# Moving the output projection's VectorE work one slot later, and re-spacing the score units of a fused attention and soft-MoE kernel

**Profiler page.** How to read it: one execution, slowest core, us unless ns; L and a number is a source line. 1 busy time by engine, 2 the same in 40 slices (tenths; PEclk the granted TensorE clock), 3 DMA queues, 4 the chain that set the end, 5 groups by cost and what they waited for, 6 DMA issues and landing times. The chain is left out here.

```text
span 1102.4 us, 19944 instructions
## 1 busy us (share of the span) xinstructions
PE 860.7 (78%) x5652; PEld 352.6 (32%) x5652; DVE 793.4 (72%) x2465; ACT 717.2 (65%) x1016; POOL 739.0 (67%) x1080
## 2 busy tenths in 40 slices
PE   5479988888888888888988898989897952453853
PEld 2122322333333233323332333323232322332742
DVE  6666777878788778878787888888875441535776
ACT  0268767777787687868786878786879841033334
POOL 4888888888888788878887888888883231200232
PEclk8679999999999999999999999999899976577897
DMA  4345344455657455646464545555554429355895
GB/s 108 77 95 97 77 96 87 106 125 106 130 109 142 87 132 108 136 87 141 95 135 89 137 103 130 111 125 116 114 106 97 91 63 276 83 147 181 282 381 214
DMA packets 336806, 141.21 MB, mean 128 GB/s; under 512 B 280528, under 2 KB 332496, under 8 KB 336592
## 3 DMA queue, kind: packets, MB, share of 16 engines
q1 hardware_dynamic: 325936, 130.68, 51.2%
q10 hardware_dynamic: 10784, 9.58, 2.6%
HBM read 43.75 MB, written 29.36 MB: 66 GB/s over the span
## 5 line engine op out<-in xcount | busy, mean ns | idle before, releaser
L594 ACT ACTIVATE res<-score 128x1024 f32<-128x1024 f32 x512 | 490.2, 1027 | 140.3 <-PE score L717 139.8
L481 POOL TENSOR_TENSOR rn<-sums,minus_half 128x32 f32<-128x32 f32 x64 | 367.5, 5742 | 68.8 <-DVE sums L1061 68.8
L734 PE MATMUL coll_ps<-res,vpad 128*32 128x512 f32 x2048 | 273.9, 614 | 1.9 <-DVE coll L1107 1.1
L717 PE MATMUL score<-stack 64*128 64x512 f16 x1024 | 176.3, 397 | 80.3 <-ACT res L594 79.4
L717 PEld LDWEIGHTS score<-stack 64*128 64x128 f16 x1024 | 39.9, 94 | 253.9 <-ACT res L594 199.5
L481 POOL TENSOR_TENSOR xrn<-xss,minus_half 128x1 f32<-128x1 f32 x64 | 42.4, 662 | 108.7 <-DVE xss L1151 108.7
L1420 POOL TENSOR_TENSOR orstd<-ovar,minus_half 128x4 f32<-128x4 f32 x16 | 16.5, 1033 | 115.3 <-DVE ovar L1465 105.6
L760 PE MATMUL f<-wv_hi,zT 128*128 128x272 f16 x256 | 65.2, 316 | 36.6 <-DVE v_raw L1041 34.6
L760 PE MATMUL f<-wqk_hi,zT 128*128 128x512 f16 x256 | 92.0, 401 | 0.0
L1115 DVE TENSOR_TENSOR y<-b,xr 128x256 f32<-128x256 f32 x60 | 25.3, 421 | 75.9 <-PE b L809 75.9
L734 PEld LDWEIGHTS coll_ps<-res,vpad 128*32 128x32 f32 x2048 | 45.2, 109 | 91.0 <-issue 69.4
(11 more groups left out here) (198 smaller groups left out, 1762.6 us busy)
## 6 DMA issues: line engine op xcount, KB each, us to landing
xs<-in_L_attn_x_dram SPq DMA_DIRECT2D x64, 128.0 KB, 3.0
xr<-in_L_attn_x_dram SPq DMA_DIRECT2D x64, 128.0 KB, 2.3
x_scratch<-x SPq DMA_DIRECT2D x64, 128.0 KB, 2.0
combine_scratch<-combT SPq DMA_DIRECT2D x16, 512.0 KB, 3.0
out_dram<-res ACTq DMA_DIRECT2D x16, 512.0 KB, 6.2
slot_out_scratch<-res SPq DMA_DIRECT2D x32, 128.0 KB
coll<-slot_out_scratch SPq DMA_DIRECT2D x16, 256.0 KB, 7.5
logit<-x_scratch SPq DMA_DIRECT2D x6, 512.0 KB, 5.3
```

What stands on the lines that cost most here:

```text
L481: return nc.gpsimd.tensor_tensor(dst, src, minus_half[:, 0:n], ALU.pow)
L594: nc.scalar.activation(res[:, u, 2 * t:2 * t + 2, :], score_ps[t][:, :, :], ACT.Sigmoid, bias=-THRESH * SHARP, scale=SHARP).then_inc(sig_d ...
L717: last = nc.tensor.matmul(score_ps[t][:, odd, :], stack[rows, b % 2, 1, pair, k * P:(k + 1) * P], stack[rows, b % 2, 0, pair, :], start=Tr ...
L734: last = nc.tensor.matmul(coll_ps[32 * q:32 * q + 32, :], vpad[:, b % 2, k, pair, HD * odd:HD * odd + 2 * HD], res[:, 2 * (w // 2) + q // ...
```

**Old kernel.**

| | before |
|---|---|
| median of 3 runs | 1099.75 us (1099.75 to 1103.47) |
| profiled execution | 1104.18 us |
| its span | 1102.4 us, mean granted clock 0.905 |
| PE matmul busy | 860.7 us (78%) |
| VectorE busy | 793.4 us (72%) |
| GpSimd busy | 739.0 us (67%) |
| ScalarE busy | 717.2 us (65%) |

**Task.**

```python
q, k = l2norm(heads(layernorm(x) @ Wq)), l2norm(heads(layernorm(x) @ Wk))   # 16 heads of 16
v = heads(x @ Wv)
resonance = sigmoid((q @ k.T - THRESH) * SHARP)                             # per head 512 x 512
modulation = resonance * gate_q[..., :, None] * gate_k[..., None, :]
x = layernorm(x + (modulation @ v) @ Wo + bo)                               # y, then x1
xn = layernorm(x) * gamma + beta
logits = einsum('bnd,des->bnes', l2norm(xn), l2norm(mu) * scale)
dispatch, combine = softmax(logits, experts), softmax(logits, experts and slots)
slot_in = einsum('bnd,bnes->besd', xn, dispatch)
h = gelu(slot_in @ w1 + b1);  slot_out = h @ w2 + b2
out = layernorm(x + einsum('besd,bnes->bnd', slot_out, combine))
```

**Change tried.** On VectorE, `residual` of a chunk moves from the end of slot c + 4 to the beginning of slot c + 5, where its three steps alternate with the biases and row statistics; `first_norm`, `sum_squares`, `normalise_dispatch` and others change places inside the slot. `wait_holder` gets a second column, so that the two small writes that hold a wait go to different places. On PE the four units of scores are separated by other groups of work, in an order that depends on j. On ScalarE the copy of the transposed logits precedes unit 1 in every slot, and unit 2 follows the copy of the gates or slots.

```diff
--- before.py
+++ after.py
@@ -102,7 +102,7 @@
         gq_col = sb("gq_col", [P, 4])
         gq_hi16 = sb("gq_hi16", [P, 1], F16)
         gate_w = sb("gate_w", [P, 2 * HD], F16)
-        wait_holder = sb("wait_holder", [P, 1])
+        wait_holder = sb("wait_holder", [P, 2])
         mu_norm = sb("mu_norm", [P, 2 * KC])
 
 
@@ -265,9 +265,9 @@
 
             return zT_loaded[c % 2], times(i, 16 * (c // 2 + 1), 16 * LOOP_SLOTS // 2)
 
-        def hold_wait():
-            nc.vector.memset(wait_holder[:], 0.0)
+        def hold_wait(k=0):
+            nc.vector.memset(wait_holder[:, k:k + 1], 0.0)
 
         def heads(ap):
             return ap.rearrange("p (h d) -> p h d", d=HD)
@@ -611,9 +611,6 @@
 
                     if attn:
                         sigmoid(i, s, 0)
-                    if attn and j != 3:
-                        sigmoid(i, s, 1)
                     c = s - 7
                     if chunk_ok(c):
                         b, t = c // TC, c % TC
@@ -624,7 +621,7 @@
                         nc.scalar.activation(logitT[:, b % 2, :, t * P:(t + 1) * P],
                                              logT_bank(c).rearrange("p (k n) -> p k n", n=P), ACT.Copy)\
                             .then_inc(logT_copied, 1)
-                    if attn and j == 3:
+                    if attn:
                         sigmoid(i, s, 1)
                     c = s + 6
                     if chunk_ok(c):
@@ -634,9 +631,6 @@
                             act.wait_ge(sums_ready, per_slot(i, c))
                         nc.scalar.activation(sqg[:, 0:2 * D], qk[:, c % 2, :], ACT.Square).then_inc(squares_ready, 1)
 
-                    if attn:
-                        sigmoid(i, s, 2)
                     b = s // TC
                     if attn and j in (0, 2):
                         half = j // 2
@@ -651,7 +645,8 @@
                         nc.scalar.activation(slotT[:, :, :, bass.ds(per_batch(i, b), 1), :].rearrange("p k e b s -> p k e (b s)"),
                                              f1[:, :].rearrange("p (k e s) -> p k e s", k=KC, s=S), ACT.Copy, scale=1.0 / W_SCALE)\
                             .then_inc(slot_copied, 1)
+                    if attn:
+                        sigmoid(i, s, 2)
                     if attn:
                         sigmoid(i, s, 3)
                     if 0 <= s + 5 < SCALAR_SPLIT:
@@ -866,43 +861,48 @@
                     if s == -3:
                         setup_mu_rows()
 
+                    def project_and_logits():
+                        if chunk_ok(s + 7):
+                            project_v(i, s + 7)
+                        if chunk_ok(s - 6):
+                            logits(i, s - 6)
                     if attn:
                         scores(i, s, 0)
                     if chunk_ok(s - 1):
                         weighted_sum(i, s - 1, 2)
-                    if attn and j != 3:
-                        scores(i, s, 1)
-                    if chunk_ok(s - 1):
                         weighted_sum(i, s - 1, 3)
                     if chunk_ok(s - 6) or chunk_ok(s - 7):
                         transpose_logits(i, s)
-                    if attn and j != 3:
-                        scores(i, s, 2)
-                    if attn and j == 3:
+                    if j == 3:
+                        project_and_logits()
+                    if attn:
                         scores(i, s, 1)
-                    if chunk_ok(s + 7):
-                        project_v(i, s + 7)
-                    if chunk_ok(s - 6):
-                        logits(i, s - 6)
-                    if attn and j == 3:
-                        scores(i, s, 2)
                     if attn and j in (0, 2):
                         gates(i, s)
                     if j == 1 and batch_ok(b - 3):
                         slot_inputs(i, s, b - 3)
+                    if j in (0, 2):
+                        project_and_logits()
+                    if chunk_ok(s + 7) and j == 3:
+                        project_qk(i, s, s + 7)
+                    if attn:
+                        scores(i, s, 2)
+                    if j == 1:
+                        project_and_logits()
                     if attn:
                         weighted_sum(i, s, 0)
+                    if chunk_ok(s + 7) and j in (0, 2):
+                        project_qk(i, s, s + 7)
 
                     if attn:
                         scores(i, s, 3)
-                    if chunk_ok(s + 7) and j != 3:
+                    if chunk_ok(s + 7) and j == 1:
                         project_qk(i, s, s + 7)
                     if attn:
                         weighted_sum(i, s, 1)
-                    if chunk_ok(s + 7) and j == 3:
-                        project_qk(i, s, s + 7)
                     if chunk_ok(s - 4):
                         output_projection(i, s - 4)
 
@@ -1118,7 +1118,7 @@
                         nc.vector.bn_stats(ybn[:, c % 2, :], y[:, c % 2, :]).then_inc(y_step, 1)
                     if step == 2:
                         dve.wait_ge(y_step, per_slot(i, 3 * c + 2, 3))
-                        hold_wait()
+                        hold_wait(1)
                         nc.vector.bn_aggr(ymv[:, c % 2, :], ybn[:, c % 2, :]).then_inc(y_step, 1)
 
                 def first_norm(i, c):
@@ -1210,16 +1210,20 @@
                 def slot(i, s):
                     b, j = s // TC, s % TC
 
+                    if chunk_ok(s + 6):
+                        add_qk_bias(i, s + 6)
+                    if chunk_ok(s - 5):
+                        residual(i, s - 5, 0)
                     if chunk_ok(s + 8):
                         row_stats(i, s + 8)
-                    if chunk_ok(s + 6):
-                        add_qk_bias(i, s + 6)
+                    if chunk_ok(s - 5):
+                        residual(i, s - 5, 1)
                     if chunk_ok(s + 8):
                         row_moments(i, s + 8)
                     if chunk_ok(s + 6):
                         shift_values(i, s + 6)
                     if chunk_ok(s - 5):
-                        first_norm(i, s - 5)
+                        residual(i, s - 5, 2)
                     if s == -8:
                         normalise(i, 0)
                         split_z(i, 0)
@@ -1228,47 +1232,42 @@
                     if s == -6:
                         setup_gate()
                         setup_mu()
                     if j == 2 and batch_ok(b):
                         gate_sums(i, b, 0)
                     if j == 0 and batch_ok(b - 1):
                         gate_sums(i, b - 1, 1)
-                    if j == 3 and batch_ok(b - 2):
-                        normalise_dispatch(i, b - 2)
                     if chunk_ok(s + 4):
                         gate_values(i, s + 4)
+                    if chunk_ok(s - 5):
+                        first_norm(i, s - 5)
+                    if chunk_ok(s + 6):
+                        sum_squares(i, s + 6)
+                    if j == 2 and batch_ok(b - 2):
+                        column_max(i, b - 2)
+                    if chunk_ok(s + 6):
+                        clamp_squares(i, s + 6)
                     if chunk_ok(s + 8) and s > -8:
                         normalise(i, s + 8)
                         split_z(i, s + 8)
-                    if chunk_ok(s + 6):
-                        sum_squares(i, s + 6)
+                    if chunk_ok(s - 5):
+                        second_norm(i, s - 5, 0)
                     if chunk_ok(s - 6):
                         scale_logits(i, s - 6)
-                    if chunk_ok(s + 6):
-                        clamp_squares(i, s + 6)
+                    if chunk_ok(s - 5):
+                        second_norm(i, s - 5, 1)
+                        split_xn(i, s - 5, 0)
+                        second_norm(i, s - 5, 2)
+                        split_xn(i, s - 5, 1)
+                        clamp_xn(i, s - 5)
+                    if j == 3 and batch_ok(b - 2):
+                        normalise_dispatch(i, b - 2)
+                    if chunk_ok(s + 5):
+                        normalise_qk(i, s + 5)
+                        split_qk(i, s + 5)
                     if j == 0 and batch_ok(b - 3):
                         split_combine(i, b - 3)
-                    if j == 2 and batch_ok(b - 2):
-                        column_max(i, b - 2)
-                    if chunk_ok(s + 5):
-                        normalise_qk(i, s + 5)
-                    if chunk_ok(s - 5):
-                        second_norm(i, s - 5, 0)
-                    if chunk_ok(s + 5):
-                        split_qk(i, s + 5)
-                    for step in range(1, 3):
-                        if chunk_ok(s - 4):
-                            residual(i, s - 4, step - 1)
-                        if chunk_ok(s - 5):
-                            second_norm(i, s - 5, step)
-                    if chunk_ok(s - 4):
-                        residual(i, s - 4, 2)
```

(4 more changed lines are left out.)

**Outcome.** New time over old: 1.0432, so slower.

| | before | after |
|---|---|---|
| median | 1100.67 us (4 runs) | 1149.07 us (4 runs, 1147.3 to 1149.84) |
| ratio after / before | | 1.0432, 95% interval 1.0412 to 1.0452 |
| profiled execution | 1104.18 us | 1149.6 us |
| its span, mean granted clock | 1102.4 us, 0.905 | 1147.8 us, 0.884 |
| PE matmul busy | 860.7 us (78%) | 871.9 us (76%) |

A forecast was written before the change was run, and what follows sets the result against it. Between 140 and 880 us the slots were taken to run at PE's pace, with about 95 of 740 us idle. 1099.75 - 30 - 6 + 4 is about 1068 us, 8 in 10 between 1043 and 1098.

The forecast's parts named there:

- That PE's waits for a free score bank would mostly go: PE, 140 to 880 us: scores wait 69.1 us for the sigmoid that empties their bank; ordinary slots should hardly wait.
- That this is worth 1.9 us a batch, 30 us in all: PE's scores: the fourth slot keeps about 3 of a batch's 4.9 us of waits, saving 30 us over 16 batches.
- That both projections ahead of unit 1 would fill the fourth slot's wait for the softmax: PE, every fourth slot: 2.74 + 0.53 us of stall behind the softmax, with both projections (1.5 us more) put ahead.
- That the waits for shifted values would lose 6 us: PE's value projection waits 17.6 us for VectorE's shift; perhaps 6 us less, VectorE no longer awaiting the output projection mid-slot.
- That start and tail keep their length: The kernel's start and tail: claimed to stay as long as before.
- 4 us given back because GpSimd's yrstd and rstd start later: GpSimd: residual and its statistics come first in VectorE's slot, so yrstd and rstd start later; 4 us added.
- The strongest way to a slower time: VectorE waits for yrstd and rstd, holding PE at b0 and shifted values; 0.5 us a slot, about 1118 us; slower 0.13.

**Why the prediction was wrong.**

The main cause of the 48.4 us: the new order ties PE, ScalarE and VectorE into a ring that must be walked once in every slot. The residual on VectorE frees the bank b0, PE's transposes of the logits wait for that, unit 1 of the scores stands behind the transposes (in every fourth slot behind the logits as well, and these behind the softmax), ScalarE's Square stands behind unit 1's sigmoids, and VectorE stands before Square with half of its slot or more still to do: from the sum of the squares to the next residual it is 7.2 to 10.2 us in nearly every slot, where it was 3.7 to 7.8 us before. Between 140 and 880 us VectorE waits 117.1 us for Square (0.5 before) and PE 82.5 us for the residual (0.2 before). With Square alone moved, straight behind unit 0's sigmoids, the kernel took 1095.2 us instead of 1149.1, less than the 1101.8 us of before beside it.

That VectorE stood idle with ready work behind the wait is plain from the trace: the softmax of the batch had ended by 423 us, and the dispatch weights made from it began at 435.3 us, behind a wait of 5.69 us. The Trainium skill, PSUM — Partial Sum Buffer, Engine vs sequencer instructions, says that VectorE's, ScalarE's and GpSimd's queues are strictly first in, first out; the trace agrees, and with the dispatch put back ahead of that wait the kernel took 1112.2 us, 37 us less.

Neither half does all of it alone. VectorE's new order with PE and ScalarE as before took 1098.1 us against 1101.8. PE's and ScalarE's order with VectorE as before took 1133.5 us, 32 us more than before. Of those 32 us, 15 went when PE's order of the fourth slot was put back (1118.1 us), and 11 more when in the third slot the projection of q and k was put back behind unit 3 (1107.3 us): it had held up the last unit, so that the softmax began 0.2 us ahead of the fourth slot instead of 1.6. The last 6 us are open; in three of ten runs they were not there.

Step by step:

- *That PE's waits for a free score bank would mostly go*: right, and by more than forecast. They fell from 69.1 to 8.1 us, and the third slot of a batch from 11.4 to 10.7 us.
- *That this is worth 1.9 us a batch, 30 us in all*: this is the step that failed. It took a wait removed from PE for time won, and did not follow what hangs on unit 1. The 61 us came back as 82.5 us before the transposes and 20.2 us before the logits, and the kernel became 48.4 us slower.
- *That both projections ahead of unit 1 would fill the fourth slot's wait for the softmax*: wrong. The logits need b0, which ScalarE's copy empties behind the softmax and unit 0. PE stood 1.88 us there, and unit 1 came at 428.0 us, though both banks were free by 426.2 us. ScalarE then stood 2.17 us before it. With unit 1 put back ahead of the projections the kernel took 1118.9 us, 30 us less.
- *That the waits for shifted values would lose 6 us*: about right, 17.6 to 8.8 us.
- *That start and tail keep their length*: wrong. From the first matmul of the scores to the last the kernel took 59.7 us more, 886.8 instead of 827.1; the stretches ahead of and behind that became 14.3 us shorter together. In all six kernels profiled with VectorE's new order these two make 260 to 262 us, in all five with the old one 270 to 275.
- *4 us given back because GpSimd's yrstd and rstd start later*: wrong in sign. The wait for rstd fell from 39.6 to 4.1 us, and that for yrstd from 22.9 to 20.0.
- *The strongest way to a slower time*, VectorE falling behind and holding PE at the emptying of b0: its end is what happened, at 1149 rather than 1118 us. Its beginning is not: VectorE waited 24.1 us for yrstd and rstd and 117.1 us for Square. Its 1118 us do not follow either: 0.5 us a slot in 64 slots is 32 us, about 1132. A chance of 0.13 was too low for it, as the forecast had put VectorE's 10.7 us of work beside a slot of 13 us without adding the wait for Square.

**What to carry to other kernels.**

Before reordering one engine, follow each moved operation through the other engines' queues until the chain comes back to the same engine, and compare that length with the period of the loop: a removed wait is time only where no such ring is longer. Put an operation that waits for another engine late in an in-order queue, or its producer early, and keep the work that the next turn waits for ahead of it. Where one engine has a long block in one turn of four, an even spacing of the others' work is not the best one: let its last unit come early, so that there is work left to cover the block, and put little between the units right behind it.

**What the hardware showed that was not expected.**

PE's waits cost more than their length. After waits of 1.82, 0.71 and 1.88 us close to each other its granted clock was 0.50, that is 1.2 GHz, and a 128x512 matmul took 0.61 to 0.63 us instead of 0.38, just in the stretch in which everything waited for unit 1. Over the whole kernel PE was busy 11.2 us longer than before with the same 5652 matmuls, so that the clock can be a part of the 48.4 us only; with Square moved it was lower than before the change, 0.895 against 0.905 over the kernel, and the kernel was faster. Busy time by stretch in the kernel after (start:end, length, busy us of PE, PEld, DVE, ACT and POOL, granted clock, share of DMA, GB/s):

```profile
424.60:426.60 2.00, 0.16 (x2) 0.00 (x0) 0.41 (x1) 1.90 (x3) 1.66 (x6) 0.96 0.77 157
426.60:428.00 1.40, 1.36 (x6) 0.74 (x6) 0.00 (x0) 0.00 (x0) 1.20 (x5) 0.50 0.00 0
428.00:430.20 2.20, 2.20 (x9) 0.64 (x9) 0.00 (x0) 1.54 (x2) 0.29 (x2) 0.58 0.00 0
430.20:432.00 1.80, 1.80 (x16) 0.37 (x13) 0.81 (x3) 1.61 (x3) 0.00 (x0) 1.00 0.00 0
```

And two of PE's matmuls there:

```profile
428.98 0.61 PE L755 MATMUL f<-wqk_hi,zT 128*128 128x512 f16 x1
...
430.27 0.38 PE L755 MATMUL f<-wqk_lo,zT 128*128 128x512 f16 x1
```

The Trainium skill, Advanced Engine Details and Errata, Clock Domains, says that PE's array is gated to 1.2 GHz when idle; the trace agrees in that the clock fell behind these waits (0.96 in the stretch of the last one, 0.50 in the next), and shows that it stayed low while PE was at work again.

A change of ScalarE's function table took 1.28 us in the trace, and the first exponential began 1.31 us after the last sigmoid ended (418.17 to 419.48 us). The Trainium skill, ScalarE: Activation LUTs, What ACT_TABLE_LOAD costs, gives about 1.28 us for the load, which agrees, and 1.38 us more for a drain, which does not show between these two instructions; here the measurement decides.
